# A transformer layer with two attentions and eight experts on 8 cores: seven PSUM banks in the prologue ring, context maxima and scores by single banks, last sums by identity products

## The chip, the cores and the metric

One Trainium2 chip (trn2), 8 cores, each with its own two of the 16 sequences and no traffic between them. The metric is device time in microseconds (us) of the slowest core, for one launch.

## What is computed

One decoder layer in float32, per core for B = 2 sequences of S = 256 tokens with D = 128 features and H = 16 heads of 8:

```
x = layernorm(x + attention(x, x, causal))           # self attention
x = layernorm(x + attention(x, ctx, no mask))        # ctx: 1601 keys for each sequence
x = layernorm(x + moe(x))                            # 8 experts, hidden width 512, exact gelu,
                                                     # router softmax, best 2 of 8, softmax of the two
attention: softmax(QK/sqrt(8)) V for each head, biases on Q, K, V and the output product
```

## The kernel before

**Engines and order.** PE is TensorE, DVE VectorE, ACT ScalarE, POOL GpSimd, SP the DMA queue. The string `ORDER` names streams by letter; `make_plan` takes the next step of each stream and so makes one list, `PLAN`. Every engine walks the same list and issues, in that order, only its own part of each step; semaphores join the parts. So the list is written out ahead, not decided on the chip, and what stands behind a waiting instruction on an engine waits too. Letters that matter: `a` first projections and rows of sequence 0 (`qk`, `keys4`, `queries4`), `b` the projection of sequence 1, `r` its rows, `k`/`v` context keys and values, `m` maxima (`max`, `shift`), `t` shift rows, `s` scores, `x` exponentials, `u` sums, `y` output copies, `z` warm matmuls, `0` to `3` the chains behind self and context attention of both sequences, `h`/`j` the expert's two halves, `o` the last sums and normalization.

**Attention.** Scores are bf16 products of three-part splits: each pair of heads lies in the two 64-row halves of TensorE's array (`half_rows`), head 0 of the pair in rows 0 to 63, head 1 in 64 to 127. Queries and keys carry extra rows: three hold minus the row maximum, so that the scores come out already shifted. The maxima are a pass of their own: for each group of 4 heads PE makes query-by-key products bank by bank (`maxima`, L639: 64 rows by 512 columns; L645 the rest), DVE reduces each bank (L1072, L1074; self attention L1060), `shift` joins them (L1085, L1092), POOL cuts the result in three parts (L1298 to L1304), PE transposes them (`shift_rows`, L739), ACT or DVE copies them into the query rows (L897, L901, L1095). Then for each tile of 128 keys: `scores` (L554; self L562 to L572), `exp` on ACT (L909), `sums` on PE (L601, 9 columns: 8 of the head and a one for the denominator). Context attention has 13 tiles in each of 4 groups of 2 sequences, 104 in all, and 208 banks of maxima; self attention 16 tiles and 24 banks.

**PSUM.** Eight banks of 512 float32. Banks 0 to 3 are two slots of two banks for scores (`slot_banks`, later for the experts' hidden layer), bank 4 (`O_BANK`) holds the sums, banks 5 to 7 are a ring (`WORK_BANK`, `WORK_BANKS` = 3) for everything else: `USES` says how many banks a step takes, and `bank`, `open_bank`, `full`, `emptied`, `wait_full` and `wait_out` count them in the plan's order. A context `max` step takes two, one for each half; PE opens the first, multiplies, opens the second, multiplies. `keys4` writes banks 0 to 3 with semaphores of its own (`keys4_full`, `rows_by_act`, `rows_by_dve`).

**Chains.** Behind the last group of a sequence: `o_copy` (L915), `o_tok` (L663, L1102, L1104), `o_t` (L920), `proj` (L754, L1113), `stat` (L1026, L1030), `rstd` on POOL (L1249, L1251), `apply` (L1124), `x_t` (L663, L925). After self attention comes `q` (L762, cut by DVE L976 to L983) and `rows_q` (L656), which the context maxima need; they also need `ld_k`, the keys' way over DRAM (`st_k`, L451, L460).

**Experts.** Float32 by three fp32r products each: `hidden` (L786 to L788), gelu on ACT (L839), cut into h_hi and h_lo (L942, L1182, L1184, L1189), `expert_out` (L801 to L803). DVE scales each expert's output (L1199) into `acc` or one of two `scaled` tiles and POOL adds them (L1345), seven times for a sequence. `sum_t` transposes the sum (L663), DVE adds the residual x2r (L1206) and `stat3`, `rstd3`, `apply3` normalize (L1026, L1215, L1249, L1251, L1221); then the output goes out (L518).

**Warm matmuls.** `FIRST_WARM` = 9 products of zeros at the start (L527) and `WARM` = 14 steps of two 256-column products in the unused half of bank 4 (L676). All 14 stand in the prologue: seven behind the first projection, three behind the first maxima, four around the first shifts.

## Time and profile before

| | us |
|---|---|
| runs shown: median of 2 (lowest, highest) | 297.4 (296.11, 298.69) |
| the profiled execution's own time | 297.34 |
| its span on the slowest core (core 5) | 295.8 |
| spans of the eight cores | 290.6 to 295.8 |
| busy PE, DVE, ACT, POOL | 261.2, 225.2, 202.1, 118.5 |

The profile is of one execution. Span is from the first to the last instruction of a core; what lies around it is in the execution's time only. Busy time of PE is modelled (its matmuls are pipelined, and ends are not recorded), so start times say more than durations there. The granted clock is the share of TensorE's full 2.4 GHz.

### The profile page before, as it was taken

The numbers are of one execution on the slowest core, as the hardware profiler recorded it, in microseconds if no ns is written. First come the engines' busy times: TensorE is split into PE (matmuls) and PEld (weight loads), VectorE is DVE, ScalarE is ACT, GpSimd is POOL, SyncE is SP. The second block draws the span as 40 slices with busy tenths as digits, with TensorE's granted clock in tenths as the row PEclk, the third lists the DMA queues.
The fourth block names the chain that finished last, engine by engine and source line by source line (L and its number), as shares of the span: only waits on it lengthen the run. The fifth ranks groups of instructions, "written<-read, shape, count | busy, mean of one in ns | idle before, by whom it ended". The sixth has DMA issues, their size and how long they took to land.

```text
span 295.8 us, 8584 instructions; the slowest of 8 cores (290.6 to 295.8 us)
## 1 busy us (share of the span) xinstructions
PE 261.2 (88%) x2701; PEld 143.8 (49%) x2701; DVE 225.2 (76%) x465; ACT 202.1 (68%) x305; POOL 118.5 (40%) x191
## 2 busy tenths in 40 slices
PE   7688897888899889999999998999989889989980
PEld 4454445533342434444343333334332579979970
DVE  1765556667777899898899999988916578898983
ACT  3436664656346667788787986989999777967730
POOL 8016441419580011300101088767185559432342
PEclk9999999999558999999999999999999999999995
DMA  6911226102807860000000022313100240004001
GB/s 149 314 60 55 55 62 139 33 0 61 180 11 148 207 138 2 1 2 3 3 0 2 2 74 84 96 53 98 36 0 3 74 143 3 0 2 143 4 0 35
DMA packets 12778, 18.33 MB, mean 62 GB/s; under 512 B 2992, under 2 KB 6976, under 8 KB 12736
## 3 DMA queue, kind: packets, MB, share of 16 engines
q1 hardware_dynamic: 12592, 17.63, 22.6%
q8 instruction: 24, 0.39, 0.6%
q10 hardware_dynamic: 144, 0.16, 0.3%
q14 instruction: 18, 0.15, 0.2%
HBM read 15.05 MB, written 2.74 MB: 60 GB/s over the span
## 4 chain that ended last, share of the span: by engine, by line
PE 62%; issue 12%; DVE 11%; ACT 6%; DMA 3%; POOL 3%; SPq 1%; DVEq 1%; POOLq 0%; ACTq 0%
PE ps L601 17%; PE ps L639 12%; PE ps L554 8%; DMA xT<-in_xt 3%; ACT pt L909 3%; DVE m_raw_c L1072 3%; PE ps L663 3%; PE ps L721 2%; PE ps L656 2%; PE ps L713 2%; PE ps L801 2%; PE ps L803 1%; PE ps L787 1%; PE ps L786 1%; PE ps L788 1%
## 5 line engine op out<-in xcount | busy, mean ns | idle before, releaser
L909 ACT ACTIVATE pt<-ps 128x1024 f32<-128x1024 f32 (+1 forms) x120 | 115.4, 996 | 27.6 <-PE ps L601 11.9
L1072 DVE TENSOR_REDUCE m_raw_c<-ps 128x1 f32<-128x512 f32 x192 | 121.1, 685 | 16.3 <-PE ps L639 13.8
L601 PE MATMUL ps<-pt,vc 128*9 128x256 f32 (+1 forms) x832 | 61.1, 384 | 0.6 <-ACT pt L909 0.4
L639 PE MATMUL ps<-kx,qx 64*128 64x512 bf16 x192 | 52.7, 397 | 5.4 <-DVE m_raw_c L1072 1.7
L554 PE MATMUL ps<-qx,kx 64*128 64x256 bf16 (+1 forms) x416 | 41.2, 275 | 2.3 <-ACT pt L909 1.5
L1298 POOL TENSOR_TENSOR m_top<-mx,one 128x8 bf16<-128x8 f32 x16 | 3.3, 208 | 87.8 <-DVE mx L1092 59.4
L639 PEld LDWEIGHTS ps<-kx,qx 64*128 64x128 bf16 x192 | 15.1, 94 | 39.7 <-issue 36.6
L839 ACT ACTIVATE ht<-ps,wc 128x256 f32<-128x256 f32 x64 | 25.8, 470 | 5.7 <-PE ps L788 5.3
L554 PEld LDWEIGHTS ps<-qx,kx 64*128 64x128 bf16 (+1 forms) x416 | 17.8, 96 | 21.1 <-issue 17.8
L601 PEld LDWEIGHTS ps<-pt,vc 128*9 128x9 f32 (+1 forms) x832 | 14.7, 89 | 24.2 <-issue 19.9
L1243 POOL TENSOR_TENSOR w_hi<-stage,one 128x512 fp32r<-128x512 f32 x16 | 17.1, 1067 | 12.5 <-PE ps L601 9.3
L1245 POOL TENSOR_TENSOR w_lo<-stage,w_hi 128x512 fp32r<-128x512 f32 x16 | 20.7, 1292 | 2.3
L801 PE MATMUL ps<-h_hi,w_lo 128*128 128x256 f32 x64 | 18.7, 292 | 0.9 <-DVE scaled L1199 0.4
L786 PE MATMUL ps<-x_hi,w_lo 128*128 128x256 f32 x64 | 18.4, 287 | 0.0
L1345 POOL TENSOR_TENSOR acc<-acc,scaled 128x256 f32<-128x256 f32 x14 | 12.5, 895 | 14.4 <-DVE scaled L1199 13.7
L787 PE MATMUL ps<-x_lo,w_hi 128*128 128x256 f32 x64 | 18.1, 283 | 0.0
L788 PE MATMUL ps<-x_hi,w_hi 128*128 128x256 f32 x64 | 18.1, 283 | 0.0
L802 PE MATMUL ps<-h_lo,w_hi 128*128 128x256 f32 x64 | 18.1, 283 | 0.0
L803 PE MATMUL ps<-h_hi,w_hi 128*128 128x256 f32 x64 | 18.1, 282 | 0.0
L1184 DVE TENSOR_TENSOR h_lo<-ht,h_hi 128x512 fp32r<-128x512 f32 x16 | 12.7, 795 | 1.6 <-ACT h_hi L935 0.4
L1060 DVE TENSOR_REDUCE mx<-ps 128x4 f32<-128x512 f32 x16 | 10.3, 686 | 4.7 <-PE ps L625 4.6
L801 PEld LDWEIGHTS ps<-h_hi,w_lo 128*128 128x128 f32 x64 | 12.2, 191 | 2.2 <-issue 2.1
(176 smaller groups left out, 429.8 us busy)
## 6 DMA issues: line engine op xcount, KB each, us to landing
stage<-in_w SPq DMA_DIRECT2D x16, 256.0 KB, 2.8
kx<-ck_scr SPq DMA_DIRECT2D x16, 150.1 KB
ck_scr<-k_part SPq DMA_DIRECT2D x18, 128.0 KB, 3.8
comb_rows<-comb_scr SPq DMA_DIRECT2D x8, 256.0 KB, 3.7
kx<-ck_scr SPq DMA_DIRECT2D x16, 100.1 KB
ctx_t<-in_ctx SPq DMA_DIRECT2D x6, 256.0 KB, 8.5
kx<-ck_scr SPq DMA_DIRECT2D x16, 50.0 KB
rows<-in_rows SPq DMA_DIRECT2D x1, 512.0 KB, 8.9
```

What stands on the lines that cost most here:

```text
L554: last = mm(dst[0:r, hd, j * S:(j + 1) * S], kv[own, 2 * hg + j, kt * P:kt * P + r], qx[b][own, 2 * hg + j, :], start=True, stop=True)
L601: last = mm(o_ps[32 * h:32 * h + VC, q0:S], v[0:r, kt, hg * HPG + h, :], p[0:r, hd, j * nq:(j + 1) * nq], start=(kt == 0), stop=(kt == per ...
L639: last = mm(bank(op, hd), qx[b][own, 2 * g + j, qt * P:(qt + 1) * P], kx[b][own, 2 * g + j, c * BANK:(c + 1) * BANK], start=True, stop=True)
L786: mm(dst, w1_lo[:, i, fs], x2_hi[b][:], start=True, stop=False)
L787: mm(dst, w1_hi[:, i, fs], x2_lo[b][:], start=False, stop=False)
L788: last = mm(dst, w1_hi[:, i, fs], x2_hi[b][:], start=False, stop=True)
L801: mm(dst, w2_lo[:, i, fs], h, start=(f == 0), stop=False)
L803: last = mm(dst, w2_hi[:, i, fs], h, start=False, stop=(f == FC - 1))
L839: last = av(ht[m % 2][:, f, :], src, ACT.Gelu, bias=cols[:, c:c + 1])
L909: av(pt[k % PT][0:r, :, 0:w], slot_banks(n)[0:r, :, 0:w], ACT.Exp, scale=SCALE).then_inc(exped, 1)
L1072: rmax(raw[:, c:c + 1], bank(op, hd), AX.X).then_inc(emptied(op, hd), 1)
L1245: tt(lo, x, hi.bitcast(F32), ALU.subtract).then_inc(done, 1)
```

## The change

- **Ring.** Until the first `scores` step the ring is banks 5, 6, 7, 0, 1, 2, 3 (`EARLY_RING`), after it 5, 6, 7 (`LATE_RING`). `place` gives each use its bank and count; all helpers read it. `keys4` becomes an ordinary user with four banks, and the first scores wait until the early uses of their slot are read out.
- **Context maxima** are steps of one bank (`half_max`, 208 of them, halves 0 and 1 in turn). **Context scores** are two steps (`scores1`, then `scores0`), each two matmuls of one half of the array, so that other steps can stand between; `scored` counts halves.
- **Last group's shift rows** use two banks, copied by ACT and DVE (`rows_of_shift`).
- **Last sums.** POOL adds only experts 1 to 6. `sum_t` is now one accumulation on PE: identity times x2r, `acc` times identity, and, once it is scaled, the last expert's `scaled_last` times identity. DVE takes its statistics and the first normalization step straight from the bank; the add of the residual is gone.
- **Warm matmuls.** The zeros live for the whole kernel. Where sums are open, a warm step adds zero products to the sums' bank. None stands ahead of the first context maxima now: two stand behind the fourth bank of them, six behind the sixteenth, two, one and one in the second sequence's maxima, two ahead of the last sums.
- **Order.** `ORDER` is new throughout. Ahead of the first context maximum the same self maxima stand as before (24 banks), but 12 of them before the first score (6 before) and 22 before the first transposition of outputs (18 before). `sum_t` and `stat3` of sequence 0 stand ahead of the last `expert_out`.

```
+LATE_RING = (5, 6, 7)
+EARLY_RING = LATE_RING + (0, 1, 2, 3)
...
-            yield from (("max", side, b, g * KT + n) for n in range(KT))
+            yield from (("half_max", side, b, 2 * KT * g + n) for n in range(2 * KT))
...
+def rows_of_shift(side, b, g):
+    twice = side == "s" or (b, g) == (B - 1, HG - 1)
+    return ("shift_rows2" if twice else "shift_rows", side, b, g)
...
-        s=[("scores", *tile) for tile in tiles],
+        s=[("scores", *tile) for tile in tiles if tile[0] == "s"]
+        + [(name, *tile) for tile in tiles if tile[0] == "c" for name in HALVES_IN_TURN],
...
 ORDER = """
-azzzzzzzaavmddzzzbvimmzmmkzzzttdkrsmsmxxuummssyxtmxkrstqkuduxmyxssdrsxmmuumyuuxyrm00t0m000sxm0mvsvti0mx0stxs0d
...
-3hjjhh3h3h33h33jjhch3h3jhhj3jhhhhhooojhjhjhhhhcjhjhhjhjjooooooo
+daaavmmibmkvmrrrmmmmkkktrttmmssmxuxussqyxmumxyutssmssmmuummxxxuuxyyt000t00its00msxx00mvk0smmkmmuzzumtqmmvddsdm
+mmxsmxmmmuymmzzzzzzumsxmyxmmmxmmysmummmmmmsmutmuxxxmmssssmyums0msssmmmuummussmmudssmdxxxxmussmmssummexdssummxs
...
+xsutxwwsxysusx2xsuussssussussu22ssu2s2xxxx22xxxsw2ussussxxxussussuyssussuuzzu233wwh333h33hhh33jh333chjjhhh33h3h
+c3jh3hh333jhjhhj3hhjhhhhjjhhhjhjjhhhhjjhooojooooooo
...
+def place(plan):
+    at, used, ring, turn = {}, [0] * BANKS, EARLY_RING, 0
+    for op in plan:
+        if op[0] == "scores" and ring is EARLY_RING:
+            ring, turn = LATE_RING, 0
+        for j in range(USES.get(op[0], 0)):
+            n = ring[turn % len(ring)]
+            at[op, j] = (n, used[n])
+            used[n] += 1
+            turn += 1
+    return at, used
...
+            def half_scores(op):
+                ...
+                if name == HALVES_IN_TURN[0]:
+                    if kt == 0:
+                        wait_shift(pe, "c", b, hg)
+                    at_least(pe, exped, n - 1)
+                own = half_rows(hd)
+                for j in range(2):
+                    last = mm(slot_banks(n)[0:r, hd, j * S:(j + 1) * S], kx[b][own, 2 * hg + j, kt * P:kt * P + r],
+                              qx[b][own, 2 * hg + j, :], start=True, stop=True)
+                last.then_inc(scored, 1)
...
+                        if sums_open(op):
+                            mm(ps[0:VC, O_BANK, 0:S], zeros[:, 0:VC], zeros[:, 0:S], start=False, stop=False)
+                        else:
+                            mm(ps[:, O_BANK, S:2 * S], zeros[:, 0:P], zeros[:, 0:S], start=True, stop=True)
...
                 elif name == "sum_t":
-                    pe.wait_ge(added, (E - 1) * (b + 1))
-                    transposed(op, [acc[b][:, qt * P:(qt + 1) * P] for qt in range(QT)])
+                    pe.wait_ge(xr_made["c"], b + 1)
+                    pe.wait_ge(added, (E - 2) * (b + 1))
+                    dst = [bank(op)[:, qt * D:(qt + 1) * D] for qt in range(QT)]
+                    mm(bank(op)[:, 0:QT * D], ident[:], x2r[b][:].rearrange("p q d -> p (q d)"), start=True, stop=False)
+                    for qt in range(QT):
+                        mm(dst[qt], acc[b][:, qt * P:(qt + 1) * P], ident[:], start=False, stop=False)
+                    wait_out(pe, ("expert_out", "e", b, E - 1))
+                    for qt in range(QT):
+                        last = mm(dst[qt], scaled_last[b][:, qt * P:(qt + 1) * P], ident[:], start=False, stop=(qt == QT - 1))
+                    last.then_inc(full(op), 1)
...
-                    act.wait_ge(scored, k + 1)
+                    act.wait_ge(scored, 2 * (k + 1))
...
-                    tt(y["e"][:], bank(op)[:, 0:QT * D].rearrange("p (q d) -> p q d", d=D), x2r[b][:], ALU.add
-                       ).then_inc(emptied(op), 1)
...
-                elif name == "expert_out" and i:
-                    n = b * (E - 1) + i
+                elif name == "expert_out" and 0 < i < E - 1:
+                    n = b * (E - 2) + i
```

## Rows read from the trace of the kernel before

**Rows 1.** The cores: span and mean granted clock of TensorE, two of eight.
```profile
core 0: 290.8 us, clock 0.993
...
core 5: 295.8 us, clock 0.961
```

**Rows 2.** Core 5 by stages: length, busy PE, PEld, DVE, ACT, POOL, clock, DMA, GB/s.
```profile
0.00:60.00 60.00, 49.84 (x548) 30.03 (x549) 33.72 (x80) 31.17 (x55) 23.70 (x65) 1.00 0.41 107
...
75.00:92.00 17.00, 15.85 (x110) 5.71 (x108) 11.91 (x23) 6.32 (x11) 9.60 (x13) 0.51 0.49 102
92.00:213.50 121.50, 115.23 (x1345) 48.21 (x1344) 110.06 (x200) 99.47 (x118) 36.30 (x60) 1.00 0.21 54
213.50:233.00 19.50, 16.72 (x215) 6.24 (x212) 8.67 (x28) 17.82 (x22) 13.23 (x17) 1.00 0.09 26
233.00:287.50 54.50, 50.52 (x404) 48.32 (x402) 45.48 (x103) 39.14 (x89) 25.20 (x26) 1.00 0.12 41
```

**Rows 3.** Context maxima (L1072) on core 0, then core 5: first and last start.
```profile
L1072 DVE TENSOR_REDUCE m_raw_c<-ps x192: 660/681/693, 60.4 to 207.2; 128x1 f32<-128x512 f32 x192
...
L1072 DVE TENSOR_REDUCE m_raw_c<-ps x192: 659/681/693, 60.7 to 212.1; 128x1 f32<-128x512 f32 x192
```

**Rows 4.** DVE's waits: self maxima in 0 to 60.7 us, context in 92 to 213.5.
```profile
DVE mx L1060 <- PE ps L625: 4.6, 4, 2.3
...
DVE m_raw_c L1072 <- PE ps L639: 6.9, 17, 1.1
```

**Rows 5.** Order of time on core 5 up to the first context maximum: start, us.
```profile
6.74 1.69 PE L676 MATMUL ps<-zeros 128*128 128x256 bf16 x14
...
13.00 1.29 DVE L1060 TENSOR_REDUCE m_late<-ps 128x4 f32<-128x512 f32 x2
...
14.75 0.67 PE L680 MATMUL ps<-xT,wc 128*128 128x256 f32 x2 [0.74 <-DMA xT<-in_xt]
...
22.19 0.75 DVE L976 SCALAR_TENSOR_TENSOR rest_k<-ps,wc,k_part 128x512 f32<-128x512 f32 x1 [0.17 <-ACT k_part L824]
...
26.98 1.53 ACT L909 ACTIVATE pt<-ps 128x1024 f32<-128x1024 f32 x2
...
45.72 0.63 PE L663 MATMUL ps<-ident,osb 128*128 128x128 f32 x4 [0.47 <-ACT qx L818]
...
60.75 3.83 DVE L1072 TENSOR_REDUCE m_raw_c<-ps 128x1 f32<-128x512 f32 x6 [1.84 <-PE ps L639]
```

**Rows 6.** Order of time on core 5's PE among the context maxima: start, us.
```profile
127.73 0.37 PE L639 MATMUL ps<-kx,qx 64*128 64x512 bf16 x1 [0.22 <-DVE m_raw_c L1072]
127.86 0.68 PE L554 MATMUL ps<-qx,kx 64*128 64x256 bf16 x8
...
134.61 0.38 PE L639 MATMUL ps<-kx,qx 64*128 64x512 bf16 x1
...
135.25 0.37 PE L639 MATMUL ps<-kx,qx 64*128 64x512 bf16 x1 [0.27 <-ACT qx L818]
...
142.15 0.39 PE L639 MATMUL ps<-kx,qx 64*128 64x512 bf16 x2
...
142.37 0.38 PE L554 MATMUL ps<-qx,kx 64*128 64x256 bf16 x4
...
142.69 0.62 PE L601 MATMUL ps<-pt,vc 128*9 128x256 f32 x8
```

**Rows 7.** Order of time on core 5: a float32 product pair, and the end.
```profile
48.70 0.68 PE L754 MATMUL ps<-wc,o_t_s 128*128 128x128 f32 x4 [0.18 <-issue]
...
285.87 1.85 POOL L1345 TENSOR_TENSOR acc<-acc,scaled 128x256 f32<-128x256 f32 x2 [1.68 <-DVE scaled L1199]
...
288.30 0.90 POOL L1345 TENSOR_TENSOR acc<-acc,scaled 128x256 f32<-128x256 f32 x1 [0.57 <-DVE scaled L1199]
...
289.34 0.41 PE L663 MATMUL ps<-ident,acc 128*128 128x128 f32 x2 [1.98 <-POOL acc L1345]
...
...
290.52 0.49 DVE L1026 BATCH_NORM_STATS2 bst_e<-y_e 128x6 f32<-128x128 f32 x2
```

More of the change, by code:

```diff
@@ L383, in wait_rows, with wait_shift @@
                 wait_out(eng, ("rows_k", "s", b, g // 2), g % 2)
+        def wait_shift(eng, side, b, g):
+            rows = rows_of_shift(side, b, g)
+            for j in range(USES[rows[0]]):
+                wait_out(eng, rows, j)
         def col(name):
@@ L441, in parts_of, with summed_up, ends_group, sums_open @@
             return k_part[:, :, k0:k0 + kn]
+        def summed_up(op):
+            return sum(ends_group(o) for o in PLAN[:PLAN.index(op)] if o[0] == "sums")
+        def ends_group(op):
+            per = units(op[1]) // HG
+            return op[3] % per == per - 1
+        def sums_open(op):
+            before = [o for o in PLAN[:PLAN.index(op)] if o[0] == "sums"]
+            return bool(before) and not ends_group(before[-1])
         block = ctx.enter_context(nc.Block())
@@ L607, in maxima @@
                 name, side, b, i = op
-                if side == "s":
-                    half, k = divmod(i, 3)
-                    if k == 0:
-                        wait_rows(pe, "s", b, 2 * half)
-                        wait_rows(pe, "s", b, 2 * half + 1)
+                half, k = divmod(i, 3)
+                if k == 0:
+                    wait_rows(pe, "s", b, 2 * half)
+                    wait_rows(pe, "s", b, 2 * half + 1)
+                for hd in range(2):
+                    open_bank(pe, op, hd)
+                    if k:
+                        mm(bank(op, hd), identb, maskq.to_broadcast([P, 4, P]), start=True, stop=False)
@@ L613, in maxima @@
+                for n in range(4):
                     for hd in range(2):
-                        open_bank(pe, op, hd)
+                        own = half_rows(hd)
                         if k:
-                            mm(bank(op, hd), identb, maskq.to_broadcast([P, 4, P]), start=True, stop=False)
-                    for n in range(4):
-                        for hd in range(2):
-                            own = half_rows(hd)
-                            if k:
-                                t, j = divmod(n, 2)
-                                pair, at = 2 * (2 * half + k - 1) + j, (t * P, t * P)
-                            else:
-                                pair, at = 4 * half + n, (P, 0)
-                            last = mm(bank(op, hd)[:, n * P:(n + 1) * P], qx[b][own, pair, at[0]:at[0] + P],
-                                      ks[b][own, pair, at[1]:at[1] + P], start=(k == 0), stop=(k == 0 or n == 3))
-                            if n == 3:
-                                last.then_inc(full(op, hd), 1)
@@ L629, in maxima @@
-                    return
-                g, i = divmod(i, KT)
-                if i == 0:
+                            t, j = divmod(n, 2)
+                            pair, at = 2 * (2 * half + k - 1) + j, (t * P, t * P)
+                        else:
+                            pair, at = 4 * half + n, (P, 0)
+                        last = mm(bank(op, hd)[:, n * P:(n + 1) * P], qx[b][own, pair, at[0]:at[0] + P],
+                                  ks[b][own, pair, at[1]:at[1] + P], start=(k == 0), stop=(k == 0 or n == 3))
@@ new lines, in half_maxima @@
+                own = half_rows(hd)
+                if i < QT * 2 * CHUNKS:
+                    j, qt, c = i // (QT * CHUNKS), i // CHUNKS % QT, i % CHUNKS
+                    last = mm(bank(op), qx[b][own, 2 * g + j, qt * P:(qt + 1) * P],
+                              kx[b][own, 2 * g + j, c * BANK:(c + 1) * BANK], start=True, stop=True)
+                else:
+                    for n in range(2 * QT):
+                        j, qt = divmod(n, QT)
+                        last = mm(bank(op)[:, n * REST:(n + 1) * REST], qx[b][own, 2 * g + j, qt * P:(qt + 1) * P],
+                                  kx[b][own, 2 * g + j, CHUNKS * BANK:SE], start=True, stop=True)
@@ L667, in _ @@
                 name, side, b, i = op
-                if name not in ("max", "scores", "sums", "hidden") and name in USES:
+                if name != "max" and name in USES:
                     for j in range(USES[name]):
@@ L684, in _ @@
                     wait_parts(pe, ("qk", side, b, 0), keys_only=True)
-                    dst = [ps[:, g, :] for g in range(HG)]
-                    for last in spread_rows(dst, range(HG), qk_part[b][:, :, S:2 * S], 1):
-                        last.then_inc(keys4_full, 1)
+                    dst = [bank(op, g) for g in range(HG)]
+                    for g, last in enumerate(spread_rows(dst, range(HG), qk_part[b][:, :, S:2 * S], 1)):
+                        last.then_inc(full(op, g), 1)
                 elif name == "queries4":
```

218 lines of the change are left out of this document (105 added, 113 removed).

## The prediction

> **What bounds the kernel now.** I read the cores first, then the span by stages, then who waits for whom, and last the order of time at the places the change touches. The cores [rows 1] differ by 5 us of span: core 0 ran at full clock almost throughout, core 5 shows 1.00, then 0.51 in the stretch 75 to 92 us [rows 2], that is the lower level (1.2 GHz) of TensorE. The result is the slowest core's, so this loss is in it. It came after a stretch in which TensorE mostly waited for VectorE. Up to the first context maximum both cores are level (60.4 and 60.7 us), at the last one they are 207.2 and 212.1 [rows 3]: the half clock cost 4.9 - 0.3 = 4.6 us.
>
> The stages of core 5 [rows 2]: up to 60 us VectorE is busy 33.7, ScalarE 31.2 of 60: nobody is full, so this is a stage of latency and of order. In 92 to 213.5 VectorE is busy 110.1 of 121.5 (91%); its idle time waited for TensorE's context maxima (6.9 us in 17 waits [rows 4]). From the last context maximum to 233 us ScalarE is busy 17.8 of 19.5: exponentials of the last group. From 233 to 287.5 TensorE runs the experts, busy 50.5 of 54.5. Then comes a serial end. So VectorE's maxima set the middle: 192 reductions lie between 60.7 and 212.1 [rows 3]. TensorE is close behind.
>
> **The change, part by part.** The sum is made against the profiled execution: 297.34 us, of which 295.8 are span and 1.5 lie around it; the median of the runs shown, 297.4, is the same.
>
> *The seven-bank ring and the new order up to the first context maximum.* Today a self maximum of sequence 0 opens two of three banks, and these are shared with projections that ScalarE empties. The first reduction starts at 13.00 and takes 1.29 for two banks, the first exponential starts at 26.98, and the output of self attention of sequence 0 is transposed at 45.72 [rows 5]. VectorE waited 4.6 us for self maxima here [rows 4]. In the new plan VectorE has more ahead of that transposition: 22 banks of self maxima instead of 18, at 0.645 each 14.2 us instead of 11.6. With the second sequence's cut (about 2), four key cuts of at most 0.75 [rows 5] and some 3 of small work, it is about 22 us from 13.00 on: 35 us if nothing stops it. One stop stays: TensorE gets the second xT only at 14.75 [rows 5]. ScalarE has the six more row copies of sequence 1 ahead of its first exponential, so I leave that at 27; behind it stand eight exponentials of 0.6 or 1.0, four output copies and one shift, 9 us: 36. I take 38 for the transposition, 7.7 earlier than today. Today 15.0 us follow until the first context maximum (45.72 to 60.75). In that stretch the new plan has four fewer banks of self maxima, but the same chain of small steps. I keep 15 and give back 0.7 for a less tight fit: the gain is 7.0. Bounds: 0 (the chain is as late as today) and 10 (all at VectorE's own pace).
>
> *No warm matmuls ahead of the context maxima.* Ten of the fourteen warm steps stood before the second projection, the first seven of them (14 matmuls, 1.69 us) at 6.74 [rows 5]. Their removal frees TensorE, which waits anyway: 0 as work. Whether the clock stays up without them is the rival below. In exchange eight stand among the first context maxima, before the place where core 5 lost its clock. I credit 1.0 of the 4.6 us, bounds 0 and 4.6.
>
> *Context maxima and scores by single banks.* The number of reductions and of matmuls is the same. What may go: TensorE blocks on the second bank of a pair. A pair takes 0.22 until the next work starts (142.15 to 142.37), but at 134.61 the second half starts only 0.64 later [rows 6]. Core 5 shows 16 such split pairs in 92 to 213.5, 8.7 us in all, some 7 more than unbroken. What is added: the two halves of a pair lie in different rows of the array and run side by side, which is why two 512-column matmuls take 0.22. By my count of the new order 38 stretches between other TensorE work hold an odd number of halves, and at 40 places two equal halves are neighbours. Such a half costs between 0.02 more (0.13 beside a score, 127.73 to 127.86, against 0.11 as half a pair) and 0.11 more (the whole 0.22 alone): 78 of them, 1.6 to 8.6 us. A score now is half 1 twice, then half 0 twice, instead of alternating: 0 to 0.11 more for each of 104, 0 to 11.4. So TensorE gains up to 7 and loses 1.6 to 20. VectorE, the fuller engine, sees only what is over the slack. I take 0 for the middle: the ring is three banks as before, and VectorE has about 9% to win but TensorE gets fuller. Bounds: 5 faster, 13 slower.
>
> What the row shows of a score today: from 142.37 until the sums at 142.69 it takes 0.32 for four 256-column matmuls of alternating halves [rows 6]. TensorE: Matmul & The Clock Gate, Part 3 (The mechanism), of the Trainium skill says that matmuls of different tiles run at the same time but start and end strictly in program order. By that rule the first half 0 of a new score cannot start before the second half 1 has, and every one of the 104 scores pays the full 0.11, the upper end above; with 1.6 for the lone halves and 7 back that is 6.0 us more TensorE time. By the rule, and with no slack, the sum would be 296; by the rows as I weigh them, with slack, it stays.
>
> *After the last maximum.* 16 exponentials stand behind the last context shift in the new plan, 14 in the old, at 17.8 us busy for this stage today [rows 2]: up to 2 us more. The last group's shift rows are split over two engines, which saves at most 0.6. I take 1.0 slower, bounds 0 and 2.
>
> *Experts.* TensorE's work is the same but for the last sums: the final sum of sequence 0 moves from the middle to just ahead of the last expert output. There TensorE waits today for VectorE, so it costs 0 there; VectorE's statistics of that sequence (0.49 for the first two [rows 7], and four steps more) stand ahead of the last scaling and may delay it by 0.4.
>
> *Last sums.* Today: last scaling, POOL's add (288.30, 0.90), two transposes (289.34, 0.41), VectorE's add of the residual, statistics at 290.52 [rows 7]. New: residual and accumulator by identity matmuls while the last scaling runs, then two more from scaled_last, statistics straight from the bank. Gone from the chain are POOL's 0.90, VectorE's add and their waits, which lie between 288.30 and 290.52. In their place: POOL's sixth add ends at 285.87 + 1.85 = 287.72 [rows 7], then one 256-column and four 128-column float32 products. Two such products (four records) took 0.68 [rows 7], so 0.34 each; for the wide one I take twice the columns less the fixed part, 0.43: 0.43 + 4 x 0.34 = 1.8, from 287.9 to 289.7; with 0.25 to VectorE, 289.9. Gain 0.6, less the 0.4 above: 0.2. Bounds 0.4 slower and 1.5 faster (all but the last two products hidden).
>
> The sum: 297.34 - 7.0 - 1.0 + 0 + 1.0 - 0.2 = 290.1. Since the first stage's gain is found on every core and the clock loss varies, I state 290.0.
>
> **The rivals.** *A: the halves make TensorE the bound of the middle (slower).* Place: 60 to 213 us. For it: TensorE has little slack there (three sums and their companions fill the stretch from 142.15 without a gap [rows 6]), and 16 splits give back only 7 us. Against it: most odd halves find a score of the other half beside them. Price: 20 us added, 7 taken back, 13 net on the path; with the first stage's gain 290 + 13 = 303. From the point where more than 7 us net reach the path it is no longer faster than before; beyond 13, with the early gain also lost, 304 to 310.
>
> *B: the clock falls early.* The prologue without warm matmuls leaves TensorE idle from about 7 to 9 us and in pieces up to 25, on every core; one fall costs 4.6 as between cores 0 and 5 [rows 3], two 9.2. 290 + 4.6 = 294.6.
>
> TensorE: Matmul & The Clock Gate, Part 1, of the Trainium skill says that the slow clock is the default and activity lifts it. The rows agree as far as they go: 1.00 while fed, 0.51 after the thin stretch. By that rule taking warm work out of a thin prologue is a price, which is this rival.
>
> *C: the early gain is not kept.* The first context maximum comes earlier, but keys, queries of group 1 and the second sequence's chain, moved behind more maxima in the new plan, hold the middle. For it: these steps share the three-bank ring and VectorE's queue. Then only 1 or 2 us remain: 296.
>
> *D: VectorE closes its gaps.* Single banks keep it fed: of 9% idle half goes, 5 us on top: 285.
>
> **How the numbers follow.** Forecast (287 to 293) 0.34, D (281 to 287) 0.20, B 0.16, C 0.16, A and worse 0.14. About 2% (6 us) is what a measurement of this kernel can tell from no change: faster means under 291.5. Under it lie three quarters of the forecast's case, all of D, a third of B, where the early gain is larger: 0.255 + 0.20 + 0.05 = 0.51. Slower than 303.3 is half of A, 0.07, and the mishaps beyond it, 0.03: 0.10. The rest, 0.39, is within 2%. The range 281 to 302 leaves out the best end of D and half of A; the forecast's own range is 286 to 294.
>
> **What would show it.** Right: the first context maximum near 53.5 us (60.7 now); the last near 201 to 206; 104 exponentials ending some 20 us behind it; statistics of the last sequence some 0.6 us sooner behind the last scaling. Single halves in front of sums that take 0.2 or more, and VectorE's waits for context maxima above 11 us, would mean A. A granted clock of 0.5 in 10 to 50 us means B. A first context maximum at 53 with a last one at 207 or later at full clock means C. The prediction is wrong if the first context maximum does not move by at least 4 us.

## The result, and the profile after

The median after is 286.94 us (286.78 to 289.10, 11 runs), before it is 296.77 us in the same comparisons (296.08 to 298.69, 10 runs): ratio 0.9676 [0.9653, 0.9699] (in brackets the 95% interval). A few executions of the kernels below stood in a slower state, with a lower clock on one die or both (the longest 317 us instead of 298); medians count them, ratios do not. The profiled execution took 286.54 us. The cores, two of eight:

```profile
core 3: 282.1 us, clock 0.992
...
core 6: 285.0 us, clock 0.975
```

The slowest core has gone from 295.8 to 285.0 us of span [rows 1]. The 10.8 us are best read from milestones of the slowest core of each kernel: core 5 before, core 6 after. First the stages of core 6 after (length, busy PE, PEld, DVE, ACT, POOL, clock, DMA, GB/s), the second row a piece of the first:

```profile
0.00:54.50 54.50, 45.43 (x509) 26.94 (x509) 33.34 (x81) 31.44 (x55) 24.31 (x67) 0.97 0.46 117
8.10:11.50 3.40, 3.37 (x51) 2.67 (x52) 1.48 (x3) 1.25 (x3) 0.00 (x0) 0.50 1.01 317
54.50:69.60 15.10, 12.97 (x102) 5.29 (x102) 13.04 (x22) 5.75 (x10) 6.64 (x7) 1.00 0.56 134
69.60:79.80 10.20, 9.83 (x69) 3.33 (x70) 7.12 (x13) 3.21 (x6) 0.95 (x5) 0.50 0.01 4
79.80:206.00 126.20, 121.33 (x1381) 53.45 (x1376) 113.08 (x211) 102.92 (x125) 45.24 (x68) 1.00 0.21 48
206.00:223.80 17.80, 17.38 (x236) 5.77 (x238) 11.51 (x27) 17.43 (x21) 15.31 (x19) 1.00 0.24 76
```

Then the context maxima, first and last start, on core 3 and core 6 after:

```profile
L1139 DVE TENSOR_REDUCE m_raw_c<-ps x192: 658/681/693, 53.4 to 203.1; 128x1 f32<-128x512 f32 x192
...
L1139 DVE TENSOR_REDUCE m_raw_c<-ps x192: 659/681/693, 54.5 to 206.0; 128x1 f32<-128x512 f32 x192
```

Beside [rows 3] (core 5: 60.7 to 212.1) this gives the account, slowest core against slowest core:

```
stage (start or length, us)              before  after  change
first context maximum at                   60.7   54.5    -6.2
first to last context maximum             151.4  151.5    +0.1
last maximum to last sums                  19.3   17.9    -1.4
experts (first hidden to last product)     53.9   52.1    -1.8
last product to last statistics             3.4    2.0    -1.4
other (between the stages)                                -0.1
span                                      295.8  285.0   -10.8
```

Order of time on core 6 after up to the first context maximum, lines of ScalarE, VectorE and TensorE (start, us, engine, line):

```profile
27.84 1.51 ACT L975 ACTIVATE pt<-ps 128x1024 f32<-128x1024 f32 x2 [0.99 <-PE ps L622]
...
35.73 1.29 DVE L1127 TENSOR_REDUCE mx<-ps 128x4 f32<-128x512 f32 x2 [1.57 <-PE ps L674]
...
40.52 1.22 PE L713 MATMUL ps<-ident,osb 128*128 128x128 f32 x8
...
49.40 0.67 PE L819 MATMUL ps<-x1t,wc 128*128 128x256 f32 x2 [0.81 <-ACT x1t L991]
...
54.48 1.29 DVE L1139 TENSOR_REDUCE m_raw_c<-ps 128x1 f32<-128x512 f32 x2 [1.83 <-PE ps L690]
```

Before, the outputs of self attention were transposed in two pieces, the second at 45.72 [rows 5] and the first on core 5 here:

```profile
44.59 0.66 PE L663 MATMUL ps<-ident,osb 128*128 128x128 f32 x4
```

Against these: the first exponential is 0.9 later (27.84 against 26.98), yet the second piece of the transposition (the last four of the eight records from 40.52 on) starts at 41.12, 4.6 us earlier. The chain behind it, 13.4 us against 15.0, gives the rest.

Which waits shrank is seen in VectorE's waits up to the first context maximum (total us, times, longest), core 5 before and core 6 after:

```profile
DVE rest_q L976 <- ACT qk_part L824: 6.7, 2, 4.8
DVE rest_k L976 <- ACT k_part L824: 2.7, 4, 1.3
```
```profile
DVE rest_q L1042 <- ACT qk_part L889: 4.0, 1, 4.0
DVE mx L1127 <- PE ps L674: 3.9, 4, 1.7
```

VectorE is as busy as before (33.3 us, 33.7 before). Its waits for the parts of keys and queries that ScalarE cuts first fell from 9.4 to 4.0 us. Its waits for self maxima fell less: 3.9 us in this row against 4.6 [rows 4], and with the rest of them (`m_late`, 0.9 against 2.2) 4.8 against 6.8.

The end of the experts on core 6 after, order of time, lines of PE, POOL and DVE:

```profile
275.74 1.87 POOL L1405 TENSOR_TENSOR acc<-acc,scaled 128x256 f32<-128x256 f32 x2 [3.52 <-DVE scaled L1264]
...
277.95 0.59 PE L866 MATMUL ps<-x2r,ident 128*128 128x256 f32 x2
...
278.38 0.61 PE L868 MATMUL ps<-ident,acc 128*128 128x128 f32 x4
278.44 0.47 DVE L1264 SCALAR_TENSOR_TENSOR scaled_last<-ps,wc,comb_rows 128x256 f32<-128x256 f32 x1
...
279.06 0.68 PE L871 MATMUL ps<-ident,scaled_last 128*128 128x128 f32 x4
...
279.85 0.49 DVE L1092 BATCH_NORM_STATS2 bst_e<-ps 128x6 f32<-128x128 f32 x2
```

Residual and accumulator are in the bank by 278.99, when the last scaling ends (278.91). Only the last products (0.68) and a hand-over lie between it and the statistics: 0.94 us. POOL's last add ended at 277.61, ahead of the products that read it.

### The profile page after: what moved, and what is told of

It is laid out like the page before. It is cut to its first block, busy times and chain, and to the rows that moved or that the text cites. A ratio compares the mean times of both kernels' runs of the same rounds, so it can differ in the third digit from the quotient of the medians.

```text
span 285.0 us, 8629 instructions; the slowest of 8 cores (281.9 to 285.0 us)
## 1 busy us (share of the span) xinstructions
PE 260.2 (91%) x2721; PEld 146.1 (51%) x2721; DVE 226.0 (79%) x464; ACT 200.8 (70%) x304; POOL 117.0 (41%) x189
## 4 chain that ended last, share of the span: by engine, by line
PE 71%; DVE 11%; issue 9%; ACT 5%; POOL 1%; DVEq 1%; POOLq 0%; ACTq 0%
PE ps L651 19%; PE ps L690 12%; PE ps L592 10%; DVE m_raw_c L1139 4%; PE ps L706 2%; ACT pt L975 2%; PE ps L774 2%; PE ps L713 2%; PE ps L796 2%; PE ps L766 2%; PE ps L858 2%; PE ps L860 2%; PE ps L859 2%; PE ps L843 2%; PE ps L845 2%
## 5 line engine op out<-in xcount | busy, mean ns | idle before, releaser
L1139 DVE TENSOR_REDUCE m_raw_c<-ps 128x1 f32<-128x512 f32 x192 | 121.0, 684 | 15.7 <-PE ps L690 14.5
L690 PE MATMUL ps<-kx,qx 64*128 64x512 bf16 x192 | 59.2, 388 | 4.9 <-DVE m_raw_c L1139 2.3
L651 PE MATMUL ps<-pt,vc 128*9 128x256 f32 (+1 forms) x832 | 60.7, 381 | 1.3 <-ACT pt L975 0.8
L592 PE MATMUL ps<-qx,kx 64*128 64x256 bf16 (+1 forms) x416 | 46.5, 274 | 0.5 <-ACT pt L975 0.3
L690 PEld LDWEIGHTS ps<-kx,qx 64*128 64x128 bf16 x192 | 16.7, 94 | 38.9 <-issue 35.9
L592 PEld LDWEIGHTS ps<-qx,kx 64*128 64x128 bf16 (+1 forms) x416 | 19.6, 95 | 19.0 <-issue 15.5
L1405 POOL TENSOR_TENSOR acc<-acc,scaled 128x256 f32<-128x256 f32 x12 | 11.9, 991 | 21.5 <-DVE scaled L1264 20.9
L981 ACT COPY osb<-ps 128x256 f32<-128x256 f32 x16 | 5.9, 372 | 13.0 <-PE ps L651 13.0
L1250 DVE TENSOR_TENSOR h_lo<-ht,h_hi 128x512 fp32r<-128x512 f32 x16 | 12.5, 784 | 1.9 <-ACT h_hi L1001 0.7
```

What stands on the lines that cost most here:

```text
L592: last = mm(slot_banks(n)[0:r, hd, j * S:(j + 1) * S], kx[b][own, 2 * hg + j, kt * P:kt * P + r], qx[b][own, 2 * hg + j, :], start=True, s ...
L651: last = mm(o_ps[32 * h:32 * h + VC, q0:S], v[0:r, kt, hg * HPG + h, :], p[0:r, hd, j * nq:(j + 1) * nq], start=(kt == 0), stop=(kt == per ...
L690: last = mm(bank(op), qx[b][own, 2 * g + j, qt * P:(qt + 1) * P], kx[b][own, 2 * g + j, c * BANK:(c + 1) * BANK], start=True, stop=True)
L1139: rmax(raw[:, c:c + 1], bank(op), AX.X).then_inc(emptied(op), 1)
```

## The experiments

Each kernel differs from the kernel after by the edit given. Ratios are to the kernel before, so 0.9676 is the mark.

**The ring with the old order.** The old `ORDER`, its letters for context maxima and scores doubled, so each pair of halves stands together; warm steps at their old places.

```
-daaavmmibmkvmrrrmmmmkkktrttmm...
+azzzzzzzaavmddzzzbvimmzmmkzzzttdkrsmsmxxuummssy...
```

> The new code with the written-out order of the kernel before (each context maxima step and each context score written as two neighbouring half steps, warm steps where they were). Theory (the order is what gains): the first context maximum stays at 59 to 61 us, several cores lose their clock behind 70 us as before, and only the shorter end remains: 295 us, up to 298 if unalternated halves of scores cost time. Rival (the ring and the single banks gain by themselves): first context maximum at 55 us or earlier, 289 to 291 us.

Measured 300.08 us, 1.0126 [1.0096, 1.0157]. The first context maximum stands at 59.3 to 60.4 us on the eight cores, against 59.1 to 60.7 before (medians 59.7 and 60.3): seven banks without a new order give at most 1 us. The middle (first to last context maximum) stays near the old one (147.1 to 148.8 on cores without a long fall of the clock). The experts took 55.7 us, 1.8 more than before, and the clock fell as before (17.1 us long on some cores). So the kernel was slower than the theory's number. Shown is only that the ring by itself does not make the early gain.

**The new order with three banks.** `place` leaves the early ring as soon as the steps that need four banks at once have passed.

```
-        if op[0] == "scores" and ring is EARLY_RING:
+        if op[0] not in ("st_k", "qk", "keys4", "queries4") and ring is EARLY_RING:
```

> The changed kernel, its seven-bank ring cut to banks 5 to 7 right behind the first rows (keys4 and queries4 keep their seven), same order. Theory (the new order needs the ring): the 12 self maxima and the rows of sequence 1 block each other, the first context maximum comes 2 to 4 us later than with seven banks (53.1 to 55.1), 289 to 291 us. Rival (the order alone does it): first context maximum within 1 us, 286.5 to 288 us.

Measured 306.74 us, 1.0371 [1.0341, 1.0401]. The sign was right, the size far off: the first context maximum came at 72.5 to 76.2 us, about 20 late, everything behind it unchanged (middle 148.5 to 149.8, experts 52.1). Order of time on core 7 of this kernel, lines of PE and VectorE:

```profile
25.90 0.83 PE L706 MATMUL ps<-qk_part,sel 32*128 32x256 bf16 x12 [1.05 <-DVE mx L1127]
27.74 1.46 PE L706 MATMUL ps<-qk_part,sel 32*128 32x256 bf16 x12 [1.01 <-ACT ks L886]
30.10 1.46 PE L706 MATMUL ps<-qk_part,sel 32*128 32x256 bf16 x12 [0.90 <-ACT qx L883]
...
33.15 1.29 DVE L1127 TENSOR_REDUCE m_late<-ps 128x4 f32<-128x512 f32 x2 [6.60 <-PE ps L674]
```

TensorE waits before each step for the reader that empties its bank, the reader waits for TensorE, and VectorE stands idle 6.6 us behind both. TensorE is thinly fed in this stretch, and its granted clock is at half for 20 to 34 us of it. As the rows suggest, the new order puts row steps of two banks side by side, which seven banks can hold and three cannot. Order and ring are one edit.

**Scores in one step again.** `scores1` issues all four matmuls, halves alternating as before the change; `scores0` is empty.

```
-                last.then_inc(scored, 1)
...
+                last.then_inc(scored, 2)
```

> The changed kernel, but each context score issued whole at the place of its first half, its four matmuls alternating between the two halves of the array as before. Theory (matmuls start in program order, so half 1 twice then half 0 twice costs 0.11 us for each neighbouring pair, and the middle is near TensorE's bound): up to 88 x 0.11 = 9.7 us less TensorE time, the middle (first to last context maximum) 2 to 4 us shorter than 149.7 at full clock, 283 to 285 us. Rival (TensorE's slack covers it): within 0.5 us of the changed kernel, 286.5 to 287.5.

Measured 287.78 us, 0.9702 [0.967, 0.9733], level with the kernel after (0.9676). Cores with one short fall of the clock (3.4 us) have a middle of 149.4 us, against 149.7 after. The half scores therefore cost the middle 0.3 us at most, and 0.2 on the cores that never fell (148.3 against 148.5 in the kernel with both places warmed, below).

The traces show why. A whole score between two sums, four matmuls, takes 0.32 us from start to start on core 5 before, and 0.32 as two halves, written half 1 twice and then half 0 twice, on core 6 after:

```profile
218.14 0.40 PE L554 MATMUL ps<-qx,kx 64*128 64x256 bf16 x4 [0.17 <-ACT pt L909]
218.46 0.62 PE L601 MATMUL ps<-pt,vc 65*9 65x256 f32 x8
```
```profile
210.54 0.40 PE L592 MATMUL ps<-qx,kx 64*128 64x256 bf16 x4
210.86 1.11 PE L651 MATMUL ps<-pt,vc 128*9 128x256 f32 x16
```

The start records of these four matmuls do not follow the program. The second matmul of each half can be told by the semaphore step that it carries. In all 55 scores of core 6 that stand alone and unbroken, the first matmuls of both halves start ahead of both second ones (at 210.536 and 210.543, then 210.656 and 210.662 here). So the halves run alternating although they are written one behind the other. Whether TensorE or a late step of the build exchanges them, the trace does not tell.

**Maxima in pairs on TensorE alone.** PE issues both halves at the place of the first; the other engines keep their order.

```
...
-                    half_maxima(op)
+                    if i % 2 == 0:
+                        for k in range(2):
+                            open_bank(pe, (name, side, b, i + k))
+                            half_maxima((name, side, b, i + k))
```

> The changed kernel, but both halves of a context maxima step issued at the place of the first, as before; order of everything else the same. Theory (single banks let TensorE do scores and sums while VectorE frees the second bank): TensorE blocks on the second bank, the middle grows by 2 to 5 us, 289 to 292 us. Rival (what a lone half costs in the array is as much as what blocking costs): within 1 us of 286.9.

Measured 318.86 us, 1.0771 [1.0744, 1.0797]; middle 175 to 182 us. Who waits for whom on core 7 in 55 to 240 us of this kernel (total us, times, longest):

```profile
DVE m_raw_c L1142 <- PE ps L690: 35.6, 49, 3.7
...
PE ps L690 <- DVE m_raw_c L1142: 15.3, 28, 1.6
```

The same view of core 6 after, in 54.5 to 206 us:

```profile
DVE m_raw_c L1139 <- PE ps L690: 14.5, 30, 1.8
...
PE ps L690 <- DVE m_raw_c L1139: 2.3, 9, 0.4
```

TensorE blocks on the second bank while VectorE works through other steps, and each then waits for the other. But this kernel breaks PE's order against the others', so the next one asks the fairer question.

**Maxima in pairs on every engine.** In the plan each odd half moves directly behind its even one.

```
-mmxsmxmmmuymmzzzzzzumsxmyxmmmxmmysmummmmmmsmutmu...
+mmxsmmxmmuymmzzzzzzummsxyxmmmmxmmysmummmmmmmsutmmu...
```

> The changed kernel with every second half of the context maxima moved in the plan, on all engines, right behind its first half; nothing else moved. Theory (the single-bank step is what lets scores and sums stand between; whole pairs cost blocking on TensorE as in the run where only TensorE's place was changed, middle 175 to 182 us): middle 155 to 175 us, 292 to 310. Rival (that run was slow because TensorE and VectorE went out of step; moved on all engines a pair is as good as two singles): middle within 3 us of 149.7, 286 to 290 us.

Measured 299.90 us, 1.0116 [1.0089, 1.0143]; middle 160.2 to 161.1 us, 11 more than after on cores with a similar clock. In this order single banks are worth some 11 us.

**Both places warmed.** Seven warm steps more, behind the first projections, where half clock stood at 8 us.

```
-daaavmmibmkvmrrr...
+dazzzzzzzaavmmibmkvmrrr...
```

> The changed kernel with seven warm steps more, at their old place behind the first projection (21 steps instead of 14). Theory (the removed warm steps are why six cores fall to half clock at 8 to 10 us): no core shows 0.5 there, the first context maximum is at 53.1 to 53.4 us on all cores (54.1 to 55.1 on those six now), 1.3 us less: 285.6 us. Rival (the fall belongs to a later thin place, or the steps delay keys4): falls at 8 to 15 us stay or first context maximum no earlier than 54.5, 286.5 to 288 us.

Measured 286.73 us, 0.9663 [0.9623, 0.9703]. No core has half clock in the first 50 us any more (five of eight in the kernel after), and none has in the three kernels below that also warm this place. The first context maximum stands at 53.4 to 54.5, against 53.1 to 55.1. So the missing warm steps were the cause of the early fall. Curing it gives 0.4 us by the ratios, which is inside their uncertainty: the added products stand in the same stretch. Cores that never fell have a span of 281.8 to 282.0 us and a middle of 148.5.

**The old last sums.** POOL adds the seventh expert, two transposes, VectorE adds the residual.

```
-                    pe.wait_ge(added, (E - 2) * (b + 1))
...
+                    pe.wait_ge(added, (E - 1) * (b + 1))
+                    transposed(op, [acc[b][:, qt * P:(qt + 1) * P] for qt in range(QT)])
```

> The changed kernel with the last sums of before: POOL adds all seven experts, PE transposes the sum, VectorE adds the residual; same place in the order. Theory (the identity products shorten the serial end by 1.4 us, from the last expert product to the last statistics: 2.0 us now, 3.4 before): 3.3 to 3.5 us there, 288.3 us. Rival (only the move of sequence 0's sums counts): within 0.5 of 286.9.

Measured 289.13 us, 0.9784 [0.9753, 0.9814]. From the last expert product to the last statistics it takes 3.9 to 4.1 us instead of 2.0, and not the 3.3 to 3.5 that I expected from the kernel before. The chain that came back, order of time on core 0:

```profile
279.61 0.72 POOL L1400 TENSOR_TENSOR acc<-acc,scaled 128x256 f32<-128x256 f32 x1
...
280.48 0.66 PE L713 MATMUL ps<-ident,acc 128*128 128x128 f32 x2 [2.43 <-POOL acc L1400]
...
281.39 0.43 DVE L1265 TENSOR_TENSOR y_e<-ps,x2r 128x256 f32<-128x256 f32 x1 [0.64 <-PE ps L713]
281.92 0.48 DVE L1084 BATCH_NORM_STATS2 bst_e<-y_e 128x6 f32<-128x128 f32 x2
```

The 0.4 to 0.7 us above the 3.4 of the kernel before come from this kernel's own order and clock. The last scaling starts 1.16 us behind the last product (278.93 against 277.77), since VectorE's normalization of sequence 0 now stands ahead of it; before it was 0.53, and in the kernel after it is 0.61. On six of the eight cores the two transposes also stood at half clock (0.66 us instead of 0.41).

**Sequence 0's last sums back among the experts.**

```
-c3jh3hh333jhjhhj3hhjhhhhjjhhhjhjjhhhhjjhooojooooooo
+c3jh3hh333jhjhhj3hhjhhhhjjhooohhjhjjhhhhjjhjooooooo
```

> The changed kernel with the last sums of sequence 0 (sum_t, stat3, rstd3) moved back to about the place of before, among the first experts of sequence 1. Theory (they take TensorE and VectorE time where both are full; the new place fills a gap): experts stage 53.5 to 56 us instead of 52.1, 288.5 to 290.5 us. Rival (it is the earlier comb_t and the mix of expert steps that shortened the stage from 53.9 to 52.1): within 0.6 us, 286.5 to 287.5.

Measured 288.12 us, 0.9754 [0.9722, 0.9786]. The experts take 53.5 us instead of 52.1: the place of these three steps is worth 1.4 us.

**The old middle behind the new prologue.** The new order up to the first context maxima with seven early warm steps, then the old order in neighbouring halves, then the new tail.

```
...
+dazzzzzzzaavmmibmkvmrrrmmmm...00msxx00mvk0sddddvxsdvxymm
+mmuuzzmmmmzuummkxmmsmmksmmtmm...
```

> The new code with an order put together of three pieces: up to the first context maximum the new order (with seven warm steps at their old place), from there to the end of the sums the order of before (halves as neighbours), behind them the new order; seven warm steps among the first context maxima. Theory (the gain lies in the prologue and behind the last maximum; the new middle, 148.3 to 149.7 at full clock, is no shorter than the old one of 146.7): first context maximum at 54, middle 147 to 149, stages behind it 17.9 to 19.5 and 52.1, 283 to 287 us. Rival (the old middle was fast only behind its own prologue, and single banks carry the new one): middle 152 us or more, 289 us or more.

Measured 298.19 us, 1.0062 [1.0034, 1.009]. The middle took 154.3 to 158.3 us, against the 147 of the old order behind its own prologue. No core kept full clock: the two at 154.3 lost it twice for 3.4 us, the slowest for 20.5 and 3.4. With 1.2 us for a piece of 3.4 (worked out below), some 5 us of the 7 on the best cores are not the clock's (an estimate). My theory fell: behind this prologue the old middle is not as short. The first part of it is not the old order letter by letter (`sddddvxsdvxymm...`, warm steps), so whether the state that the prologue leaves or one of these steps makes it late stays open.

**All warm steps in the prologue.** The fourteen stand ahead of 25 us, none in the middle.

```
-daaavmmibmkvmrrrmmmmkkktrttmm...mmxsmxmmmuymmzzzzzzumsx...
+dazzzzzzzaavmmzzzibmkvmrrrmmmmzzzzkkktrttmm...mmxsmxmmmuymmumsx...
```

> The changed kernel with all fourteen warm steps in the prologue, as before (seven behind the first projection, three behind the first maxima, four behind the self maxima of sequence 0), none later. Theory (the eight steps among the first context maxima shorten the fall of the clock near 62 to 72 us): falls there last 10 to 17 us on most cores, the middle is 151 to 154 us on them, 287.5 to 289.5 us. Rival (they do nothing, the thin place is elsewhere): falls of 3.4 to 10.2 us as in the changed kernel, 286 to 287 us.

Measured 288.30 us, 0.9727 [0.9702, 0.9752]. The middle as one window, on a core without any fall of the clock. Core 0 before:

```profile
60.40:207.20 146.80, 135.87 (x1513) 56.95 (x1512) 132.24 (x239) 111.78 (x140) 54.09 (x80) 1.00 0.25 60
```

Core 1 of this kernel (halves and the new order, no warm products in the middle):

```profile
55.30:202.00 146.70, 139.41 (x1524) 59.57 (x1524) 132.74 (x244) 111.91 (x140) 52.87 (x80) 1.00 0.24 55
```

Core 2 of the kernel with both places warmed (halves and warm products):

```profile
54.40:202.90 148.50, 140.78 (x1549) 61.33 (x1548) 132.99 (x244) 111.91 (x140) 52.99 (x80) 1.00 0.24 55
```

In the new order with its lone halves TensorE's busy time in the middle is 3.5 us higher (135.87 to 139.41), and the middle is as long as before: slack covers it. The 3.5 us are those of the whole new order, which also has eleven matmuls more in this window; no run has the halves of the maxima alone. VectorE's waits for context maxima stay too (11.0 us in 24 waits, then 10.8 in 26). The 24 warm products of the middle add 1.4 us of TensorE (140.78) and 1.8 us of length (146.7 to 148.5), VectorE's waits rise to 12.5 in 29. Why 3.5 us of the one are free and 1.4 us of the other are not stays open; the products stand close together, mostly among the first context maxima, and the halves are spread over the whole stretch. Without them two cores end at 281.2 us, the best spans seen, but the other six fell to half clock for 10.2 to 20.5 us, and the slowest ended at 286.9. So the move of the warm steps into the middle is still worth having: with all of them back in the prologue the median is 1.4 us higher (288.30 against 286.94). On the slowest core of each trace the middle took 152.2 us instead of 151.5, and the first context maximum came at 55.7 instead of 54.5.

**More warm steps in the middle.** Seven early, twelve more among context maxima 8 to 32.

```
-mmxsmxmmmuymmzzzzzzumsxmyxmmmxmmysmummmmmmsmutmu...
+mmmxsmxmmmuyzzzzmmzzzzzzumsxmyxmmzzmxmmysmummmmmmsmuzzzztmu...
```

> The changed kernel with seven warm steps at the old early place and twelve more spread over banks 8 to 32 of the context maxima (33 steps). Theory (the remaining falls at 62 to 72 us come from a thin stretch and cost 1.2 us for 3.4 us and 2.8 for 10.2): no fall before 270 us, all cores at 281.7 to 282, 283.5 us. Rival (the added products delay the maxima as much as the clock gives back): 285.5 to 287 us.

Measured 289.64 us, 0.977 [0.9744, 0.9795], worse than theory and rival. The falls are gone or short (3.4 us, twice on two cores), but the middle takes 151.4 to 154.4 us: 2.9 more than 148.5 even on the cores that never fell (2 and 7).

**One copy less for VectorE.** The last context shift back in one bank, both row copies on ScalarE.

```
-    twice = side == "s" or (b, g) == (B - 1, HG - 1)
+    twice = side == "s"
```

> The last shift of the context maxima goes back to one bank with both row copies on ScalarE; nothing else changes. In the traces ScalarE spends 19.0 us from the last context maximum to its last exponential before (16.6 of them exponentials, 2.45 else: two row copies 1.16 behind a wait of 0.35, the x2t copy 0.56, osb 0.38) and 17.5 after (16.5 exponentials, 0.94 else: one row copy, osb). Theory: ScalarE sets this stretch, so one more copy (0.57) and perhaps the wait (0.35) come back on the path: the stage from the last maximum to the last sums goes from 17.9 to 18.5-18.8 us, the time to 287.5-287.9. Rival: the stage ends by TensorE's sums and VectorE's routing (the second copy ran beside an idle gap), then it stays 17.9 and the time 286.9. Second rival: a missing bank in the ring shifts all later uses, and the experts change by more than 0.5 us.

Measured 289.24 us (287.87 to 290.55, 6 runs), 0.9786 [0.9741, 0.983]. ScalarE in order of time behind the last maximum: core 5 before (maximum at 212.1), core 6 after (206.0), core 0 of this kernel (206.4):

```profile
211.85 2.98 ACT L909 ACTIVATE pt<-ps 128x1024 f32<-128x1024 f32 x3
214.87 0.56 ACT L925 ACTIVATE x2t<-ps,wc 128x256 f32<-128x256 f32 x1
215.79 1.16 ACT L897 COPY qx<-ps 3x512 bf16<-3x512 bf16 x2 [0.35 <-PE ps L739]
216.97 3.04 ACT L909 ACTIVATE pt<-ps 65x1024 f32<-65x1024 f32 x3
219.90 0.38 ACT L915 COPY osb<-ps 128x256 f32<-128x256 f32 x1
220.15 10.78 ACT L909 ACTIVATE pt<-ps 128x1024 f32<-128x1024 f32 x11
```
```profile
205.00 4.69 ACT L975 ACTIVATE pt<-ps 128x1024 f32<-128x1024 f32 x5 [0.34 <-PE ps L592]
209.58 0.57 ACT L967 COPY qx<-ps 3x512 bf16<-3x512 bf16 x1
210.19 1.93 ACT L975 ACTIVATE pt<-ps 65x1024 f32<-65x1024 f32 x2
212.08 0.37 ACT L981 COPY osb<-ps 128x256 f32<-128x256 f32 x1
212.43 11.03 ACT L975 ACTIVATE pt<-ps 128x1024 f32<-128x1024 f32 x12
```
```profile
209.99 1.16 ACT L963 COPY qx<-ps 3x512 bf16<-3x512 bf16 x2
```

ScalarE sets this stretch. Behind the last maximum it spends 16.5 us in exponentials in both kernels; the rest was 2.45 us before and is 0.94 after. With the copy back the stage takes 18.5 us on seven cores and 18.6 on one, against 17.9: its 0.6 us is shown. The other 0.9 (the wait of 0.35 and the copy of x2t, now earlier) is read from the rows only. The second rival holds too: the shifted ring makes the experts 52.7 instead of 52.1 us. Together that is 1.2 of the 2.3 us between the medians; the rest goes with the clock (in three of the six executions the slowest core's mean is 0.968, in the profiled one of the kernel after 0.975) and was not taken further.

No version beat the kernel after beyond the uncertainty; the one with both places warmed is level with it.

## Why the prediction was right or wrong

The forecast, 290.0 in 286 to 294, took 7.3 us off; 9.8 came off. The largest term came near its size by a path that is only in part the one I gave, and three small terms behind the last maximum, together forecast at +0.8, measured -4.6.

- **Up to the first context maximum: 7.0 forecast, 6.2 measured** on the slowest core, 5.8 between the medians of the eight cores (60.3 and 54.5). I had put the transposition (45.72 before) at 38 and 15.7 us behind it, with the looser fit; the same piece came at 41.1, with 13.4 behind it. These misses, 3.1 and 2.3 us, run against each other, and that the total fits is partly luck. VectorE's waits for self maxima, which I named, gave 2.0 us; its waits for ScalarE's first cuts of keys and queries gave 5.4. The kernels above show that the gain needs both edits: at most 1 us by the ring alone, 20 us lost by the order alone. I had treated the ring as what frees VectorE; what is shown is that the new order needs it.
- **No early warm steps (rival B).** Its cause came true, its price did not. On five of eight cores half clock stood for 3.4 us, from 8.1 us on core 6 (second row of the stages) to 9.8 on core 0. On core 1, in the same 3.4 us at full clock, TensorE did 65 matmuls instead of 51. The first context maximum came at 53.1, 53.4 and 54.1 on the cores without that fall and at 54.5 to 55.1 on the five with it: 1.2 us between the medians, not the 4.6 that I took from a fall of 17 us in a full stretch. The rule of the Trainium skill that I set beside it (TensorE: Matmul & The Clock Gate, Part 1: the slow clock is the default, activity lifts it) agrees with the early fall and with its absence once the place is warmed.
- **Clock credit of 1.0: its size was fair, its working was not.** On the slowest core half clock in the middle shrank from 17.1 to 10.2 us. But the warm products that stand there now lengthen the middle by 1.8 us at full clock, so that slowest against slowest the two cancel (151.4 and 151.5). I had counted the warm steps' removal in the prologue and not their arrival in the middle. Undoing this part alone, with all warm steps back in the prologue, costs 1.4 us between the medians.
- **Middle 0 (rivals A and D).** 0.1 measured, slowest core against slowest, with the two clock terms above in it. The new order with its halves costs TensorE 3.5 us of busy time, inside my 1.6 to 20, and slack covers all of it (146.7 against 146.8 without warm products). Neither does VectorE gain: its waits for context maxima were not cut (11.0 us before, 10.8 in the kernel without warm products in the middle). That D's gain did not come does not say that single banks are worth nothing: undone within this order they cost 11 us. The order was built on them. Of the two signs that I gave for A, one came: a single half in front of sums takes 0.30 to 0.31 us from start to start (ten on core 6 between 80 and 206 us), as much as a pair there takes at least (0.31):

```profile
100.45 0.38 PE L690 MATMUL ps<-kx,qx 64*128 64x512 bf16 x1
...
100.76 0.62 PE L651 MATMUL ps<-pt,vc 128*9 128x256 f32 x8
```

  The other did not: from 31 us behind the first context maximum on, VectorE waited 7.3 us in 20 waits for context maxima, against 6.9 in 17 [rows 4]. Over the whole middle of the slowest cores it was 14.5 against 13.8. A lone half in front of sums costs TensorE what I feared, and the path did not feel it.
- **The program-order rule** of the Trainium skill (TensorE: Matmul & The Clock Gate, Part 3, The mechanism) would by my working have made it 296. The price that I drew from it, 0.11 us for each score, was not there: a score takes 0.32 us from start to start written either way, and undoing the halves of the scores changed the middle by 0.3 us at most. The Trainium skill says there that matmuls of different tiles start in program order; the recorded starts of the 55 scores above do not keep it, and here the measurement decides.
- **After the last maximum: +1.0 forecast, -1.4 measured.** The step that failed is "16 exponentials stand behind the last context shift in the new plan, 14 in the old". I counted in the plan from the shift. Counted in the trace from the last maximum, exponentials take the same 16.5 us. What decides is the rest of ScalarE's list, and there the split of the row copies, which I held for a small offset, is worth 0.6 by itself.
- **Experts: 0.4 delay forecast, -1.8 measured.** The delay itself was 0.1: the last scaling starts 0.61 us behind the last product, 0.53 before. I looked for what the moved steps of sequence 0 cost at their new place, and not for what they had cost at the old one: 1.4 us, as putting them back shows. The last 0.4 stays open; the phase of the ring is one candidate, since a shift by one bank alone moved the experts by 0.6.
- **Last sums: gain 0.6 forecast, 1.4 measured against before, and 2.0 when undone alone (0.4 to 0.7 of these are that kernel's own, see above).** I put POOL's sixth add at the head of the new chain and all 1.8 us of products behind it. The products do take 1.8 (277.95 to 279.74), but POOL is done 0.3 before they start, and residual and accumulator run beside the last scaling. My upper bound, "all but the last two products hidden", 1.5, was what happened.

Rival C did not occur: without the warm products the middle took no longer (146.7 against 146.8) for what the prologue had pushed into it, and the early gain was kept to the end.

## What to carry to other kernels

A ring size and a written order are one design: judge neither with the other held fixed, and expect that half of such an edit can be far worse than nothing (the order without the ring came 20 us late here). A step that is moved is priced at both places; what it frees where it stood was three times what I feared where it went. Count what stands behind a milestone in the trace, engine by engine, and not behind a plan step, and give warm matmuls the price of ordinary work wherever the next engine waits for TensorE, beside the fall of the clock that they save.

## What the runs showed of the hardware

- A stretch of half clock costs far less than its length. In kernels with the same middle, one of 3.4 us costs 1.2 (148.5 against 149.7), one of 10.2 costs 2.9 (148.5 against 151.4); in the kernel before one of 17.1 cost 4.6 [rows 3].
- A small amount of TensorE work can cost as much as itself, or a little more, where VectorE waits for it: with 1.4 us of warm products the middle was 1.8 us longer, and VectorE's waits 1.7 us.
- Four matmuls, two of one 64-row half of the array and then two of the other, are recorded as starting in alternation: the first of each half 0.007 us apart, the second ones 0.12 us later (210.536, 210.543, 210.656, 210.662 on core 6). Writing them alternating gains nothing (0.32 us either way).
- Which cores fall differs from core to core under one program: without warm steps in the middle, two cores never fell and one fell for 20.5 us, with first context maxima within 1.2 us of one another (54.5 to 55.7). The slowest of eight pays, so an edit that helps the best core (281.2 against 281.9 in the kernel after) can lose on the result (286.9 against 285.0).
